# Attention and top-2 experts on one core: stacked copies in halves, the second row's parts on other engines, one spare matmul behind each fill of the first unit

### What is the reference?

```python
def attention(x, W_dq, W_uq, W_dkv, W_uk, W_uv, W_o):
    c_q, c_kv = x @ W_dq, x @ W_dkv
    Q = (c_q @ W_uq).reshape(B, S, 16, 8)
    K = (c_kv @ W_uk).reshape(B, S, 16, 8)
    V = (c_kv @ W_uv).reshape(B, S, 16, 8)
    scores = jnp.einsum('bqhd,bkhd->bhqk', Q, K) / math.sqrt(8)
    attn = softmax(jnp.where(causal, scores, -inf))
    return jnp.einsum('bhqk,bkhd->bqhd', attn, V).reshape(B, S, 128) @ W_o

def experts(x, We, be, Wg, bg):
    gates = softmax(x @ Wg + bg)
    top, idx = top_k(gates, 2)
    top = top / sum(top)
    return sum over the two of top * (x @ We[idx] + be[idx])

x = x + attention(layernorm(x), ...)
x = x + experts(layernorm(x), ...)
```

### What does the change do?

- The heads are ordered so that the four head pairs of a unit are adjacent, and every stacked copy is made in two halves of 64 KB, one for each unit; the first unit's halves are all issued first. A unit's first max fill waits for its own half alone.
- Row 0: ScalarE, not VectorE, makes the second parts. Row 1: ScalarE also copies the raw products out of PSUM, and GpSimd makes second and third parts from them; VectorE has none of it. Row 1's stacked copies stand at step 26 of the program on SyncE and GpSimd, and no longer directly behind row 0's.
- One full-array matmul of zeros stands behind each max fill of unit 0: 512 columns for the first 12, 256 for the last 12. Two more stand ahead of the first fill. Unit 0's turn stands ahead of unit 1's first max fill, with 4 such matmuls behind it in place of the 12 between the next fills.
- The second half of a unit's shift rows is issued by ScalarE, not SyncE. The bias parts on VectorE move from the start to step 33. The zero matmuls at the program's start (WARM) need only the zero tile and are 10, 2, 2, 1; the first transposes wait for their own token tile.

```diff
@@ -40,8 +40,12 @@
 LAG = 5
 NSM = 3
 NPR = 3
-WARM = (4, 3, 2, 1)
-SHIFTING = (0, 3, 3, 3, 3)
+NK = 2
+WARM = (10, 2, 2, 1)
+SHIFTING = 4
+LANDING = 2
+STACK1 = 26
+BIAS = 33
 
 
 PREP = {2: dict(ln1=33, ln1_var=35, ln1_out=37, ln1_out2=38, xT=44, q=48, k=50, stack=53, v=92),
...
@@ -255,10 +261,10 @@
 
         def max_slot(u, n):
 
-            return n if u == 0 else NF + NMF * (u - 1) + n + (n > 0)
+            return n if u == 0 else NF + NMF * (u - 1) + n + (n > 0 or u == 1)
 
         def turn_slot(u):
-            return NF + NMF * u + (u < NU - 1)
+            return NF + NMF * u + (0 < u < NU - 1)
 
         def qk_bank(b, o):
...
@@ -338,23 +344,49 @@
                 return (MA, MB)[k % 2]
             return [SM[2], SA[0], SA[1], PV, MA, MB, SM[0], SM[1]][k]
 
+        def nth(b):
+
+            return b + 1 if b == 0 else b
+
         def stacked(b):
 
             return 16 * (NDMA if b > 1 else len(PARTS))
 
-        def spread(engine, b, level, o, done):
-
-            engine.wait_ge((s_p1, s_p2, s_p3)[level][o], b + 1)
-            src = (PT1, PT2, PT3)[level][:, b % 2, o, :]
+        def spread(engine, b, level, o, g, done):
+
+            if b == 1 and level > 0:
+                engine.wait_ge(s_split[o], level + 1)
+            else:
+                engine.wait_ge((s_p1, s_p2, s_p3)[level][o], nth(b) if level else b + 1)
+            src = (PT1, PT2, PT3)[level][SUB * g:SUB * g + SUB, b % 2, o, :]
             for n, pair in enumerate(PARTS):
                 if pair[o] == level:
-                    engine.dma_start((QS, KS)[o][n:P:STEP, b, :, :], src).then_inc(done, 16)
+                    engine.dma_start((QS, KS)[o][n:P:STEP, b, 4 * g:4 * g + 4, :], src).then_inc(done[g], 16)
+
+        def stacked_in(engine, b, heads=(0, 1)):
+
+            for g in heads:
+                engine.wait_ge(s_qs[b][g], stacked(b))
+                if b < NK:
+                    engine.wait_ge(s_first[b][g], 16 * len(PARTS))
 
 
         def first_row_in(engine):
 
-            engine.wait_ge(s_qs[0], stacked(0))
-            engine.wait_ge(s_first[0], 16 * len(PARTS))
+            stacked_in(engine, 0)
+
+        def shift_part(engine, u, part):
+
+            if part == 0:
+                engine.wait_ge(s_hi, u + 1)
+            else:
+                engine.wait_ge(s_smr, turn_slot(u) + 1)
+            b, g, r = u // 2, u % 2, PAD + STEP * part
+            for s in range(2):
+                h = 4 * g + 2 * s
+                engine.dma_start(QS[r:P:P // 2, b, h:h + 2, :],
+                                 SH[4 * I * part:4 * I * (part + 1), u % 2, SUB * s:SUB * s + SUB]
+                                 ).then_inc(s_sh[u % 2], 16)
 
         @block.sync
         def _(sp):
@@ -369,25 +401,15 @@
 
             def stack(b):
 
-                for level in range(3):
-                    for o in range(2):
-                        if b > 1 or o == 0:
-                            spread(sp, b, level, o, s_qs[b])
+                for g in range(2):
+                    for level in range(3):
+                        for o in range(2):
+                            if b >= NK or o == 0:
+                                spread(sp, b, level, o, g, s_qs[b])
 
             def shift_rows(u):
 
-                b, g = u // 2, u % 2
-                for part in range(2):
-                    if part == 0:
-                        sp.wait_ge(s_hi, u + 1)
-                    else:
-                        sp.wait_ge(s_smr, turn_slot(u) + 1)
-                    r = PAD + STEP * part
-                    for s in range(2):
-                        h = 4 * s + 2 * g
-                        sp.dma_start(QS[r:P:P // 2, b, h:h + 2, :],
-                                     SH[4 * I * part:4 * I * (part + 1), u % 2, SUB * s:SUB * s + SUB]
-                                     ).then_inc(s_sh[u % 2], 16)
+                shift_part(sp, u, 0)
 
             def store(b, t):
                 if b == B - 1 and t >= 2:
@@ -418,10 +440,11 @@
             sp.dma_start(BE[:, :], be.rearrange("e (a o) -> (e a) o", o=NE * DO // P)).then_inc(s_be, 16)
             stack(0)
             first_row_in(sp)
-            stack(1)
             load_x(2)
             pad_rows(1)
             for now in range(NF * (NU + 1) + 2 * LAG):
+                if now == STACK1:
+                    stack(1)
                 for b in range(2, B):
                     if now == PADS[b]:
                         pad_rows(b)
@@ -475,13 +498,21 @@
                 pool.tensor_tensor(RS[:, k, b, t], VE[:, k, b, t], mhalf[:, t], ALU.pow).then_inc(s_rs[k], part[1])
 
             def third_part(b, o):
-                pool.wait_ge(s_p2[o], b + 1)
-                if b >= 2:
-                    pool.wait_ge(s_qs[b - 2], stacked(b - 2))
-                if b >= 2 and o == 1:
-                    pool.wait_ge(s_first[b - 2], 16 * len(PARTS))
+                pool.wait_ge(s_p2[o], nth(b))
+                stacked_in(pool, b - 2)
                 pool.tensor_tensor(PT3[:, b % 2, o, :], RES[:, b % 2, o, :], PT2[:, b % 2, o, :],
                                    ALU.subtract).then_inc(s_p3[o], 1)
+
+            def split_second(o):
+
+                raw, p1, p2, p3 = (RES[:, 1, o, :], PT1[:, 1, o, :], PT2[:, 1, o, :], PT3[:, 1, o, :])
+                pool.wait_ge(s_p1[o], 2)
+                pool.wait_ge(s_raw[o], 1)
+                pool.tensor_tensor(raw, raw, p1, ALU.subtract).then_inc(s_split[o], 1)
+                pool.wait_ge(s_split[o], 1)
+                pool.tensor_copy(p2, raw).then_inc(s_split[o], 1)
+                pool.wait_ge(s_split[o], 2)
+                pool.tensor_tensor(p3, raw, p2, ALU.subtract).then_inc(s_split[o], 1)
 
             def expert_sums(b, t):
@@ -509,18 +540,20 @@
             pool.wait_ge(s_vone, 2)
             rstd(0, 0)
             rstd(0, 1)
-            for level in range(3):
-                spread(pool, 0, level, 1, s_first[0])
-            for o in range(2):
-                third_part(1, o)
+            for g in range(2):
+                for level in range(3):
+                    spread(pool, 0, level, 1, g, s_first[0])
             pool.memset(VB[:, 1, :, :, :], 0.0).then_inc(s_vz, 1)
             value_ones(1)
             pool.wait_ge(s_vone, 4)
+            for o in range(2):
+                split_second(o)
             pool.memset(BEP[:, :], 0.0).then_inc(s_bz, 1)
-            first_row_in(pool)
-            for level in range(3):
-                spread(pool, 1, level, 1, s_first[1])
             for now in range(NF * (NU + 1) + LAG):
+                if now == STACK1:
+                    for g in range(2):
+                        for level in range(3):
+                            spread(pool, 1, level, 1, g, s_first[1])
                 for b in due("ln1_var", now):
                     rstd(0, b)
                 for b in due("ln2_var", now):
@@ -544,23 +577,23 @@
         def _(pe):
             def xT(b):
                 pe.wait_ge(s_const, 5)
-                pe.wait_ge(s_ln[0], T * (b + 1))
                 if b >= 2:
                     ma_free(pe, "xT", b)
                 for t in range(T):
+                    pe.wait_ge(s_ln[0], T * b + t + 1)
                     last = pe.transpose(x_bank(b)[:, t * P:(t + 1) * P], TOK[:, b, t, :], ident[:, :])
                 last.then_inc(s_xtp, 1)
 
             def keep_warm(n):
 
                 for _ in range(WARM[n]):
-                    pe.matmul(SM[0][:, :], identb[:, :], ZR[:, :], start=True, stop=True)
-
-            def keep_busy(count):
+                    pe.matmul(SM[0][:, :], ZR[:, 0:P], ZR[:, :], start=True, stop=True)
+
+            def keep_busy(count, columns=S):
 
                 pe.wait_ge(s_r[1], 1)
                 for _ in range(count):
-                    pe.matmul(MB[:, :], identb[:, :], ZR[:, :], start=True, stop=True)
+                    pe.matmul(MB[:, 0:columns], ZR[:, 0:P], ZR[:, 0:columns], start=True, stop=True)
 
             def turn_down_weights():
                 pe.wait_ge(s_wq, 16 * 5)
@@ -600,10 +633,9 @@
 
             def max_fill(u, n):
                 b, g, F = u // 2, u % 2, max_slot(u, n)
+                if n == 0:
+                    stacked_in(pe, b, (g,))
                 if n == 0 and g == 0:
-                    pe.wait_ge(s_qs[b], stacked(b))
-                    if b < 2:
-                        pe.wait_ge(s_first[b], 16 * len(PARTS))
                     pe.wait_ge(s_const, 10)
                     pe.wait_ge(s_pad[b], 64)
                 if F >= NSM:
@@ -616,7 +648,7 @@
                               start=True, stop=False, skip_group_check=True)
                 for j in range(m):
                     for s in range(2):
-                        h = 4 * s + 2 * g + j0 + j
+                        h = 4 * g + 2 * s + j0 + j
                         last = pe.matmul(bank[SUB * s:SUB * s + SUB, SUB * c * j:SUB * c * (j + 1)],
```

(71 more changed lines are left out.)

### What did one profiled run look like?

One profiled execution on the slowest core, in us unless ns is written; L12 is line 12 of the kernel. 1 busy time (PEld: TensorE's weight loads), 2 busy tenths in 40 slices (PEclk: granted clock), 3 DMA queues, 4 the chain that ended last, 5 costly groups with the idle time before them and its releaser, 6 DMA issues.

```text
span 236.6 us, 6798 instructions
## 1 busy us (share of the span) xinstructions
PE 198.0 (84%) x2713; PEld 98.6 (42%) x2713; DVE 168.6 (71%) x479; ACT 122.0 (52%) x273; POOL 70.0 (30%) x106
## 2 busy tenths in 40 slices
PE   3973999888869869889998799899958889997990
PEld 1351352454325335553443356344424544454430
DVE  5698994973995787888665888876567853036876
ACT  3351000735654655664764666376665557873370
POOL 7379300100310110100664201036440100636555
PEclk9997557958997999999999999999999999999996
DMA  5273973600452054000000000000000000000001
GB/s 142 50 202 101 229 140 102 139 0 3 123 158 79 5 159 111 6 6 0 14 15 14 14 3 5 2 3 14 12 19 9 3 6 4 11 14 3 8 12 44
DMA packets 16079, 11.74 MB, mean 50 GB/s; under 512 B 3664, under 2 KB 15664, under 8 KB 16048
## 3 DMA queue, kind: packets, MB, share of 16 engines
q1 hardware_dynamic: 15040, 9.64, 16.7%
q0 software_dynamic: 576, 1.57, 2.8%
q10 hardware_dynamic: 432, 0.10, 0.2%
HBM read 1.73 MB, written 1.05 MB: 12 GB/s over the span
## 4 chain that ended last, share of the span: by engine, by line
PE 53%; DVE 24%; issue 7%; ACT 5%; DMA 4%; POOL 4%; SPq 2%; DVEq 0%; POOLq 0%; ACTq 0%
PE PV L687 10%; DVE MX L1057 7%; PE SM L620 7%; PE SA L665 4%; PE MA L762 4%; PE SA L659 4%; PE SM L614 4%; DVE TOK L1036 3%; PE MB L762 3%; POOL RS L475 2%; PE MA L584 2%; DMA QS<-PT 2%; DVE ST L1018 2%; PE MB L563 2%; ACT FT L907 2%
## 5 line engine op out<-in xcount | busy, mean ns | idle before, releaser
L1057 DVE TENSOR_REDUCE MX<-SM 128x1 f32<-128x512 f32 (+5 forms) x192 | 97.3, 551 | 29.0 <-PE SM L620 28.6
L886 ACT ACTIVATE PR<-SA 128x512 f32<-128x512 f32 x136 | 77.3, 599 | 59.7 <-PE SA L665 58.6
L620 PE MATMUL SM<-KS,QS 64*64 64x64 bf16 (+7 forms) x512 | 62.0, 313 | 0.0
L614 PE MATMUL SM<-MSK,identb 64*64 64x64 bf16 (+1 forms) x384 | 43.2, 225 | 11.3 <-DVE MX L1057 6.0
L665 PE MATMUL SA<-QS,KS 64*64 64x64 bf16 (+5 forms) x504 | 47.2, 286 | 0.0
L687 PE MATMUL PV<-PR,VB 128*32 128x256 f32 (+7 forms) x544 | 41.0, 414 | 0.0
L659 PE MATMUL SA<-MSK,identb 64*64 64x128 bf16 (+2 forms) x272 | 30.2, 229 | 4.5 <-DMA QS<-SH 2.8
L492 POOL TENSOR_TENSOR PROD<-PROD 128x512 f32<-128x512 f32 x12 | 15.2, 1271 | 55.6 <-ACT PROD L923 55.6
L614 PEld LDWEIGHTS SM<-MSK,identb 64*64 64x64 bf16 x384 | 20.0, 109 | 24.5 <-DVE MX L1057 16.5
L659 PEld LDWEIGHTS SA<-MSK,identb 64*64 64x64 bf16 x272 | 13.7, 106 | 38.7 <-ACT PR L886 23.3
L475 POOL TENSOR_TENSOR RS<-VE,mhalf 128x4 f32<-128x4 f32 (+1 forms) x9 | 8.6, 951 | 69.4 <-DVE VE L1026 69.3
(11 more groups left out here) (161 smaller groups left out, 246.4 us busy)
## 6 DMA issues: line engine op xcount, KB each, us to landing
QS<-PT SPq DMA_DIRECT2D x24, 128.0 KB, 2.4
KS<-PT POOLq DMA_DIRECT2D x12, 128.0 KB, 4.5
KS<-PT SPq DMA_DIRECT2D x12, 128.0 KB, 2.5
X<-in_L_attn_x_dram SPq DMA_DIRECT2D x4, 256.0 KB, 3.8
QS<-ZR SPq DMA_DIRECT2D x8, 128.0 KB, 2.9
KS<-ON SPq DMA_DIRECT2D x8, 128.0 KB, 3.0
out_dram<-TOK SPq DMA_DIRECT2D x15, 64.0 KB, 1.5
QS<-SH SPq DMA_DIRECT2D x32, 4.0 KB
```

What stands on the lines that cost most here:

```text
L614: pe.matmul(bank[SUB * s:SUB * s + SUB, 0:m * SUB * c].rearrange("p (j w) -> p j w", j=m)[:, :, SUB * i:SUB * c], identb[k, k], MSK[k, 0, ...
L620: last = pe.matmul(bank[SUB * s:SUB * s + SUB, SUB * c * j:SUB * c * (j + 1)], QS[k, b, h, SUB * i:SUB * c], KS[k, b, h, 0:SUB * c], start ...
L886: act.activation(PR[:, turn_of % NPR, q:q + m, 0:w], att_bank(u, t)[:, :].rearrange("p (j w) -> p j w", j=m), ACT.Exp, scale=SCALE).then_i ...
L1057: dve.tensor_reduce(MX[:, u % 2, q:q + m, c - 1], SM[F % NSM][:, 0:m * SUB * c].rearrange("p (j w) -> p j w", j=m), AX.X, ALU.max).then_in ...
```

### How fast was the old version?

| | |
|---|---|
| time, median of 3 executions | 243.66 us (241.44 to 246.67) |
| the profiled execution: time, span | 238.45 us, 236.6 us |
| busy: TensorE, VectorE, ScalarE, GpSimd | 84%, 71%, 52%, 30% of the span |
| granted TensorE clock over the span | 0.933 |

### What was predicted before the run?

The prediction placed the effect in the first 45 of 236.6 us, with VectorE limiting unit 0. Its terms, 3 + 0.7 + 2.5 + 1 - 0.7 = 6.5 us, took 243.66 to about 237 us, range 231.5 to 242.5.

### Faster or slower?

Change in run time: -3.8%.

The changed kernel took 231.5 us (median of 10 executions, 229.73 to 233.71), the kernel before 243.4 us (10 executions, 238.6 to 246.67). The ratio is 0.962, with a 95% interval of 0.956 to 0.968. Executions disturbed by a lower granted clock, such as those of the kernel before from 242 us on, are left out of the ratio, which is why it is not 231.5 / 243.4.

What follows compares the result with a forecast made beforehand.

Steps and rivals of the forecast that it cites:

- earlier start: Before unit 0's first max fill: with the first unit's halves issued first, copies land near 18.4 us, 3 us gained.
- shorter turn: From unit 0's turn through unit 1's first fills: full clock, two queues, turn first, 4 matmuls left, 2.5 us gained.
- the last 2 us of the old wait: Before unit 0's first max fill at 21.43 us: 1.98 us in which TensorE waits for GpSimd's key copies.
- The step on unit 0: Inside unit 0: VectorE limits, so a full clock gives at most about 0.7 us.
- The strongest rival: Clock halves before or in unit 0, spare matmuls cost some 7.5 us, end near 245 us; slower by over 2%: 0.09.
- the 1 us of saved shift waits: Later units save part of the shift wait, perhaps 1 us in all, less ScalarE's time to issue.
- the 0.7 us lost to the bias parts: Bias parts now stand in a stretch where VectorE is in demand: 0.7 us lost.

### Why was the prediction right, and which of its steps were not?

The forecast was 237 us from 243.66, a gain of 6.5 us from an earlier start, a shorter turn and little else; 231.5 us were measured, with a ratio of 0.962 (0.956 to 0.968), a gain of some 9 us. The direction and the first cause were right. That the range held is in part luck: 231.5 us is its lower bound to the digit, and the steps erred in opposite directions. The base was uneven too: 243.66 us is the median of executions of 241.44 to 246.67 us, while the rows that the 6.5 us were worked out from come from one of 238.45 us, from which 6.5 us less is 232. In the two profiles set side by side (238.45 and 230.4 us) the stages gave 3.8 us at the start, -2.0 in the first unit and 2.5 from its turn to the first attention fill, where the forecast had 3, 0.7 and 2.5.

**The main cause is the earlier start.** The first fill of unit 0 (the first eight heads of the first row) waited for all copies of row 0; now it waits for its own half of them, and starts at 17.65 us in place of 21.43. With the wait for both halves put back, and the full clock kept through unit 0, the first fill was again at 21.45 us and the kernel took 236.1 us in place of 231.15; the ratios to the kernel before, 0.990 (0.982 to 0.998) and 0.965 (0.952 to 0.977), do not overlap. The forecast named this term rightly and had it too small: 3 us, against 3.8 us in the traces and 5 to 6 us in the kernel's time, of which 1.5 us in that run stand in a later stretch that varies as much without the edit.

The forecast put the last 2 us of the old wait down to the key copies, which GpSimd issues, and the trace bears it out: the last query copy landed at 19.45 us, the last key copy was issued at 15.42 and landed 5.9 us later, near 21.3 us, and SyncE, which waits for the same copies, waited last for a key copy. The rows are of the timeline, of the DMA issues (us to landing at the end) and of the waits (us in total, times, longest):

```profile
15.42 0.53 POOL L351 DMA_DIRECT2D KS<-PT  x1
KS<-PT POOLq DMA_DIRECT2D x1, 128.0 KB, 5.9
SPq L347 <- DMA KS<-PT: 6.1, 1, 6.1
```

It is not always the key copies: in a second profile of before the chain ahead of the first fill, there at 23.39 us, ends in a query copy issued by SyncE, and so it does in the run with both halves awaited. In the changed kernel the first fill still follows a key copy: the last one of its half was issued at 14.78 us and landed near 17.6.

**The new turn is the second part, and less of it is shown.** With the old turn put back alone, the kernel took 234.05 us beside 231.15, but the intervals of the two ratios overlap. The forecast had 2.5 us from the turn to the first attention fill, and the traces show 2.5 (6.58 to 4.11 us). It named a full clock there, fewer spare matmuls, two queues and the turn placed first, and the runs part these in two. With the old order the stretch took 6.58 us at a granted clock of 0.69, and 4.82 and 4.79 us at 1.00; with the new order it took 4.90 us at 0.63, and 4.11 us at 1.00. So the order gave 0.7 us at full clock and 1.7 us at the lower one, and the clock the rest. Fewer matmuls, queues and place were not told apart.

**Behind the first attention fill no gain is shown to be the change's.** From there to the turn of unit 2 the two profiles differ by 3.3 us (38.72 and 35.45 us). But a second execution of the kernel before took 35.80 us there, and another one of the changed kernel 38.84. Within each kernel the longer time went with the lower granted clock; between the turns of unit 1 and unit 2 the four took 20.60 and 20.91 us at 1.00, and 22.13 and 22.40 us at 0.92.

**The step on unit 0 failed, with its sign.** The forecast read that VectorE limits unit 0 and concluded that a full clock could only help, by 0.7 us. Unit 0 became 2.0 us longer (12.37 to 14.39 us). The spare matmuls that hold the clock also stand in TensorE's program order: TensorE is busy in 13.96 of the 14.39 us and is now what limits. Without them unit 0 took 12.01 us. The price should have been set against VectorE's pace fill by fill: fills of 384 columns start 0.63 us apart with a spare matmul behind each, and 0.53 us apart without one, at full clock in both runs.

**The strongest rival did not come about, and the spare matmuls are not shown to pay.** The forecast feared that the clock would fall before or in unit 0 and make the spare matmuls cost 7.5 us (12 at 0.45 us and 12 at half of it are 8.1). The granted clock was 1.00 up to 36 us. Yet no gain came of it in the time: without the spare matmuls in unit 0 the clock fell at 23 us, and the kernel took 231.0 us, 0.969 of before (0.960 to 0.979), where the change took 231.15. With the spare matmuls alone added to the kernel before, the granted clock rose from 0.934 to 0.970, and the kernel took 240.6 us, 1.012 of before (1.000 to 1.023). This does not make the clock indifferent: within the kernel before, executions took 238.51, 242.82 and 246.41 us at 0.934, 0.913 and 0.901. On the price the Trainium skill's page "TensorE: Matmul & The Clock Gate", section "Wait — 56ns, not 53.3ns?", gives 215.7 ns from start to start for 512 columns at full clock. The trace agrees: in another profile of the changed kernel four spare matmuls behind the turn took 1.04 us where a single one takes 0.39, which is 0.22 us for each further one.

**What stays open.** The forecast's two small terms were not measured apart. For the 1 us of saved shift waits: from unit 3's turn to the end the kernel before took 135.9 us and the changed one 134.9, but the run without the spare matmuls took 133.2 there and the one with them alone 137.9, so 1 us lies within the scatter. For the 0.7 us lost to the bias parts: at their new place they are four instructions of 0.17 us on VectorE, and whether these lay on the path is not shown. The start and the turn, put back one at a time, moved the median by 5.0 and 2.9 us of the 9.2 us between the last comparison's medians (240.39 and 231.15 us), but both figures hold some of the varying stretch above and are no clean sum. No run undid alone the second row's parts, taken off VectorE.

### What carries over to other kernels?

When a stage waits for a batch of copies of which it needs only a part, split the copies by consumer, and issue the first consumer's part first: the bytes stay the same, and here the stage started 3.8 us earlier, for twice as many issues of 0.5 to 0.6 us each. A matmul that feeds nothing is a purchase: set its time, fill by fill, against the slack of TensorE in that stage, and compare kernels by time, not by granted clock. When an engine that did not limit gets more work, look at each step of the engine that limited, not at their mean, for who limits next. Before a difference between two profiles is put down to an edit, see what two executions of one kernel differ by in the same stretch: here 2.9 and 3.4 us.

### What was not expected of the hardware?

Without the spare matmuls the clock fell to half inside unit 0, where TensorE was busy in 9.85 of 12.01 us, by the trace, with matmuls on quarters of the array (64 by 64); with one full-array matmul behind each of the same fills TensorE was busy in 13.96 of 14.39 us, and the granted clock was 1.00 throughout. In the kernel before, TensorE was busy with the same fills in 11.97 of unit 0's 12.37 us, and the granted clock was 0.50 throughout; it rose between 36 and 42 us, after the first full-array matmuls at 34.99 us. The Trainium skill's page "TensorE: Matmul & The Clock Gate", section "What's actually happening", says that the throttled state is the default and that activity releases it; in these 12.37 us the trace shows no release. No run changed the kind of the matmuls alone.

A higher mean granted clock did not go with a shorter time: at 0.970 the kernel with the spare matmuls added took 237.92 to 241.25 us, at 0.934 or 0.935 the one without them 237.75 to 240.51.

A cast of 128 by 8 values, one of the bias parts, took 2.90 us on VectorE at its old place, from 18.14 us on, while GpSimd ran a subtraction and a memset, and 0.17 us at its new one; why was not tested.
